# Mixer: the four chunks' decay differences of a head as one TensorE product

## What was changed

Each chunk gets three rows of its own on the j side: `of_j` holds three rows of constant 1 and then 3 x 4 rows of sums, 128 columns per head pair, row 3 + 3c + part holding chunk c's sums. On the i side `of_i` holds the three rows of sums and twelve constant rows, which are -1 in the columns of their own chunk and 0 elsewhere. One product of 15 rows and 512 columns then gives the differences of all four chunks. The copies into `of_j` are made per chunk.

```diff
-C_N = C_ONES + 2 * P
+C_BLOCKS = C_ONES + P // 2
+C_N = C_BLOCKS + T // 2
+CHUNKS_AT, D_ROWS = 3, 3 + 3 * NT
...
-    of_j = sb("m_of_j", [P, PAIRS, T], BF16)
+    of_j = sb("m_of_j", [P, PAIRS * T], BF16)
...
-    rest_done, rows_done = counted("rest_done", 2), counted("rows_done", 16 * 12)
+    rest_done, rows_done = counted("rest_done", 2), counted("rows_done", 16 * 6 * (1 + NT))
...
         for e in range(2):
-            for rows_of, at, source in ((of_i, NS * e + 3, C_ONES + P), (of_j, NS * e, C_ONES)):
-                sp.dma_start(rows_of[at:at + 3, :, :].rearrange("p a t -> p (a t)").bitcast(F32)
-                             .rearrange("p (a t) -> p a t", t=P),
-                             consts[0:3, source:source + P].unsqueeze(1)
-                             .broadcast_to([3, PAIRS * T // (2 * P), P])).then_inc(ones_done, 16)
+            at = NS * e
+            sp.dma_start(of_i[at + CHUNKS_AT:at + D_ROWS, :, :].rearrange("p a t -> p (a t)").bitcast(F32)
+                         .rearrange("p (a t) -> p a t", t=T // 2),
+                         consts[0:D_ROWS - CHUNKS_AT, C_BLOCKS:C_N].unsqueeze(1)
+                         .broadcast_to([D_ROWS - CHUNKS_AT, PAIRS, T // 2])).then_inc(ones_done, 16)
+            sp.dma_start(of_j[at:at + CHUNKS_AT, 0:PAIRS * P].bitcast(F32).rearrange("p (a t) -> p a t", t=P // 2),
+                         consts[0:CHUNKS_AT, C_ONES:C_BLOCKS].unsqueeze(1)
+                         .broadcast_to([CHUNKS_AT, PAIRS, P // 2])).then_inc(ones_done, 16)
...
                     sp.dma_start(of_i[at:at + 1, :, :], of).then_inc(rows_done[1], 16)
-                    sp.dma_start(of_j[at + 3:at + 4, :, :], of).then_inc(rows_done[1], 16)
+                    for c in range(NT):
+                        row = at + CHUNKS_AT + 3 * c
+                        sp.dma_start(of_j[row:row + 1, 0:PAIRS * P].rearrange("o (a t) -> o a t", t=P),
+                                     of[:, c * P:(c + 1) * P]).then_inc(rows_done[1], 16)
...
-                for c in range(NT):
-                    cols = slice(c * P, (c + 1) * P)
-                    for e in range(2):
-                        r, p = slice(NS * e, NS * e + 6), ORDER[2 * k + e] // 2
-                        mm = pe.matmul(psD[e][:, cols], of_j[r, p, cols], of_i[r, p, cols], start=True, stop=True)
-                        if c == NT - 1:
-                            mm.then_inc(diff_full[1], 1)
+                for e in range(2):
+                    r, p = slice(NS * e, NS * e + D_ROWS), ORDER[2 * k + e] // 2
+                    pe.matmul(psD[e][:, :], of_j[r, p * P:(p + 1) * P], of_i[r, p, :], start=True,
+                              stop=True).then_inc(diff_full[1], 1)
...
-    for at, two in ((0, 0x3F803F80), (P, 0xBF80BF80)):
-        c[:, C_ONES + at:C_ONES + at + P] = np.array(two, np.uint32).view(f)
+    c[:, C_ONES:C_BLOCKS] = np.array(0x3F803F80, np.uint32).view(f)
+    for t in range(NT):
+        at = C_BLOCKS + t * P // 2
+        c[3 * t:3 * t + 3, at:at + P // 2] = np.array(0xBF80BF80, np.uint32).view(f)
```

## What the kernel has to compute

```python
logA = einsum('hoc,bthc->btho', W_logA, x)[..., 0] + b_logA[:, 0]
cum  = cumsum(swapaxes(logA, 1, 2), axis=-1)          # (B, H, T)
diff = cum[..., :, None] - cum[..., None, :]          # i, j
A_ss = where(causal, exp(where(causal, diff, 0.0)), 0.0)
G = einsum('bihn,bjhn->bhij', Cm, Bm)
Y = einsum('bhij,bjhc->bihc', A_ss * G, X)
```

## The kernel as it stood

| | before |
|---|---|
| time, median of 3 | 1039.12 us |
| the profiled execution's own time | 1039.32 us |
| its span | 1037.6 us |
| mean granted TensorE clock | 0.97 |
| TensorE busy (matmul) | 964.1 us, 93% |
| VectorE busy | 827.6 us, 80% |
| ScalarE busy | 700.6 us, 68% |
| GpSimd busy | 645.2 us, 62% |
| row copies issued by SyncE (L278, L279) | 96, 8.0 KB each |

### One profiled run, no edit

The page is one execution under the profiler, slowest core; times in us unless marked ns, Lnnn a source line. Parts: engine busy times, 40 slices in busy tenths (PEclk is TensorE's granted clock), DMA queues, the critical chain, the costliest instruction groups (busy, mean ns, idle before and its releaser), DMA issues.

```text
span 1037.6 us, 28651 instructions
## 1 busy us (share of the span) xinstructions
PE 964.1 (93%) x10976; PEld 711.9 (69%) x10976; DVE 827.6 (80%) x1612; ACT 700.6 (68%) x1230; POOL 645.2 (62%) x508
## 2 busy tenths in 40 slices
PE   4999999999997779999999999999999999999976
PEld 2666666666676557687777776777777768777754
DVE  3577877867868888988888888888888888888742
ACT  4686677677673557686786776867867667678542
POOL 1433533633547677787787786877877768778710
PEclk9889989989988999999999999999999999999997
DMA  3400000000002110101010101010101111101000
GB/s 110 130 5 6 2 6 6 3 5 6 4 24 80 30 24 17 27 22 28 22 28 17 32 18 27 23 27 23 27 19 41 27 28 32 38 22 39 17 12 20
DMA packets 21009, 27.80 MB, mean 27 GB/s; under 512 B 3276, under 2 KB 13068, under 8 KB 20492
## 3 DMA queue, kind: packets, MB, share of 16 engines
q1 hardware_dynamic: 20876, 25.98, 9.9%
HBM read 8.18 MB, written 2.10 MB: 10 GB/s over the span
## 4 chain that ended last, share of the span: by engine, by line
PE 51%; POOL 13%; issue 12%; DVE 11%; ACT 9%; POOLq 0%; DVEq 0%; ACTq 0%
PE f_bank L1078 14%; PE m_G L453 5%; POOL f_ssq L1451 5%; PE f_bank L1227 5%; PE f_bank L1250 4%; PE f_bank L1120 4%; POOL f_rot L1455 3%; PE m_Y L339 3%; ACT m_CT L553 3%; DVE f_hT_rest L1492 2%; POOL f_rot L1442 2%; DVE m_AG L791 2%; PE f_bank L1212 2%; DVE f_ssq L1597 2%; PE f_bank L1106 2%
## 5 line engine op out<-in xcount | busy, mean ns | idle before, releaser
L1442 POOL TENSOR_TENSOR f_rot<-f_rot,f_by_sin 128x512 f32<-128x512 f32 x128 | 169.4, 1328 | 113.6 <-DVE f_by_sin L1590 113.6
L622 POOL TENSOR_SCALAR_AFFINE_SELECT m_AG<-m_AG 128x512 f32<-128x512 f32 x128 | 97.5, 783 | 160.5 <-DVE m_AG L791 160.3
L1451 POOL TENSOR_TENSOR f_ssq<-f_ssq,half_neg 128x16 f32<-128x16 f32 x64 | 187.5, 2930 | 5.3
L1455 POOL TENSOR_TENSOR f_rot<-f_rot,f_ssq 128x1024 f32<-128x1024 f32 x64 | 121.8, 1903 | 10.0 <-POOL f_ssq L1451 1.3
L791 DVE TENSOR_TENSOR m_AG<-m_G,m_decay 128x512 f32<-128x512 f32 x128 | 82.3, 684 | 50.6 <-PE m_G L453 47.9
L1643 DVE TENSOR_REDUCE f_top<-f_bank 128x4 f32<-128x512 f32 x128 | 87.7, 685 | 24.0 <-PE f_bank L1250 24.0
L1587 DVE TENSOR_TENSOR f_rot<-f_bank,f_cos 128x512 f32<-128x512 f32 x128 | 87.4, 683 | 18.7 <-ACT f_sq L1341 18.6
L1341 ACT ACTIVATE f_sq<-f_bank 128x512 f32<-128x512 f32 x128 | 75.8, 592 | 36.2 <-PE f_bank L1078 29.2
L1354 ACT ACTIVATE f_V_here<-f_bank 128x512 f32<-128x512 f32 x64 | 38.3, 598 | 87.4 <-PE f_bank L1078 87.4
L1078 PE MATMUL f_bank<-f_wqkv_first,f_hT_first 128*128 128x512 f32 x192 | 95.1, 495 | 0.0
L1645 DVE TENSOR_TENSOR f_less<-f_bank,f_top 128x512 f32<-128x512 f32 x128 | 88.5, 691 | 4.4
(11 more groups left out here) (168 smaller groups left out, 2424.0 us busy)
## 6 DMA issues: line engine op xcount, KB each, us to landing
f_V_prev<-f_V_here SPq DMA_DIRECT2D x112, 130.0 KB, 2.3
f_w<-wf SPq DMA_DIRECT2D x2, 1557.0 KB, 7.5
X<-x SPq DMA_DIRECT2D x8, 256.0 KB, 2.8
out<-X SPq DMA_DIRECT2D x8, 256.0 KB, 2.4
m_w_whole<-wm SPq DMA_DIRECT2D x1, 1096.0 KB, 7.1
m_of_i<-m_cum_parts SPq DMA_DIRECT2D x48, 8.0 KB
m_of_j<-m_cum_parts SPq DMA_DIRECT2D x48, 8.0 KB
const<-consts SPq DMA_DIRECT2D x1, 720.0 KB, 5.2
```

The source lines that it names most:

```text
L622: pool.affine_select(ag, ag, pattern=[[0, NT], [1, P]], compare_op=ALU.is_ge, fill=0.0, base=0, channel_multiplier=-1).then_inc(causal_don ...
L1442: pool.tensor_tensor(rot[:, u % 2, part], rot[:, u % 2, part], by_sin[:, part], ALU.add).then_inc(rot_done[0], 1)
L1451: pool.tensor_tensor(rnorm[:, :], ssq_c[:, :], half_neg[:, :], ALU.pow).then_inc(rnorm_done[0], 1)
L1455: pool.tensor_tensor(heads, heads, rnorm[:, :].unsqueeze(2).broadcast_to([P, 2 * HEADS, DH]), ALU.mult).then_inc(unit_done[0], 1)
```

## Forecast, written ahead of the run

The prediction took SyncE's serial queue of row copies, which TensorE's first differences await, as the bound. It summed 1039 + 96 (copies) - 4 (products) + 6 (half clock) = 1137 us, between 1098 and 1152.

## Timing with the edit

The edit cost 10.1% of the run time.

| | before | after |
|---|---|---|
| time, median of 4 runs each | 1037.75 us | 1143.47 us |
| ratio | | 1.1006, 95% interval 1.0973 to 1.1039 |
| span of the profiled execution | 1037.6 us | 1139.0 us |
| TensorE busy | 964.1 us, 93% | 976.5 us, 86% |
| mean granted TensorE clock | 0.970 | 0.931 |

The kernel became 10% slower, inside the predicted range. The median before differs from the 1039.12 us given ahead of the prediction, because a fourth run was added to those three. Sequence 2 (counted from 0) shows where the time went. The fence is the timeline of SyncE's issues and TensorE of the changed kernel (start us, length us, engine); it answers to the earlier trace rows, where twelve issues lie ahead of a difference.

A forecast was written before the change was run, and what follows sets the result against it.

The forecast's parts named there:

- The queue of copies: SyncE's row copies ahead of a sequence's first difference: already the wait that ends last, with TensorE idle 0.74 us.
- the first one's slack: First sequence: last copy landed by about 27.25 us, difference came at 28.87, so it pays 1.6 us less.
- A copy of 2 KB: SyncE's issues: if 2 KB costs the same as 8 KB, eighteen more add 12.2 us a sequence, 96 us in all.
- The path to no slowdown: SyncE's issue time goes by bytes: thirty copies 8.9 us against 8.2, kernel about 1037 us; chance within 0.5% 0.02.
- The middle case: SyncE's issue time of a smaller copy, the main doubt: at 0.45 us each, added time near 60 us.
- The products: TensorE's chain per step: 0.33 us falls to about 0.25, over perhaps two thirds of 64 steps some 4 us back.
- Half clock after the idle wait: TensorE idling 12 us may restart at half clock: under 1 us a sequence, 6 us in all.
- The sum: Whole kernel: 1039 + 96 for copies - 4 for products + 6 for clock = 1137 us.

## Looking back

### Why the prediction was right, and where its small terms missed

The main cause of the 10% is the number of DMA issues. SyncE issues the copies of the running sums one after the other, each 0.635 us long and 0.68 us from the next, and TensorE's first differences of a sequence wait for the last of them. With thirty issues per sequence instead of twelve, the time from the first cast of the sums to the first difference grew from 84.4 to 177.9 us over eight sequences. TensorE's idle time at its end grew from 2.9 to 95.5 us, because its projections cover a queue of twelve and not one of thirty. Shown from both sides: the old products with the new copies took 1143.62 us beside 1040.09 for the kernel before, a ratio of 1.0997 where the full change has 1.1006 (1143.47 against 1037.75 us), and the new products with twelve issues, which leave out three chunks' sums, took 1038.51 us beside 1037.31.

- The queue of copies was forecast as the wait that already ended last: right for six of the eight sequences. In the trace before, their first difference came 1.37 to 1.38 us after the last issue's end, with TensorE idle ahead of it (0.74 us in the sequence that was read). In the last sequence TensorE was busy until 0.15 us later, and the first one's slack was in the forecast. So nearly every further issue was paid in full.
- A copy of 2 KB was forecast to cost SyncE what one of 8 KB does, 18 x 0.68 = 12.2 us a sequence, 96 us in all less the first sequence's slack: right, 93.5 us measured. The term was 2.5 us large; from the end of the last issue to the first difference it took 1.15 us with 2 KB copies and 1.37 with 8 KB ones (about 1.7 us over eight sequences). The rest is that starts are not always 0.68 us apart, as the forecast had it "whatever the other engines do": single steps took up to 1.35 us before and 1.06 after, and what goes beyond 0.68 was 2.0 us before and 1.2 after. The first sequence paid 10.4 us; 10.6 were forecast.
- The path to no slowdown, issue time by bytes (0.16 us for 2 KB), did not occur: the median was 635 ns for both sizes. (That path also counted 8 us for the products, twice what the sum did.) The middle case, 0.45 us an issue, fell with it.
- The products were forecast to give back 4 us, from 0.33 to 0.25 us a step over two thirds of 64 steps (by its own figures 3.4 us; no row gave the 0.25): this term missed. Two products of 512 columns hold TensorE's chain for 0.32 us, and with the products changed alone the ratio was 1.0007 (0.9988 to 1.0025), where 4 us less would be 0.996. Six matmuls and six weight loads fewer per step bought nothing; in either form each half of the rows streams 512 columns per step.
- Half clock after the idle wait was forecast at 6 us: the right mechanism, somewhat small. The stretches from a sequence's first to last difference grew by 7.4 us (169.9 to 177.3), and their mean granted clock fell from 0.91 to 0.85. With TensorE kept busy on products nobody reads during the same wait, they were 169.2 us at 0.90 and the kernel took 1132.61 us. The whole worth of the busy wait by the medians is 10.9 us; with the old products and the new copies these stretches grew by 11.9 us, at a clock of 0.81. One profiled execution stands for each kernel, and what the clock takes differs between executions.
- The sum was 96 - 4 + 6 = 98 us. Between the two profiled executions (1039.32 and 1140.85 us) it was 101.5: 93.5 for the wait, nothing for the products, 7.4 for the stretches behind it. So the sum came close in part by luck: the gain that did not come (4 us) and the clock term that was small (1.4 us) were partly offset by the large term of the copies (2.5 us). The medians lie 105.7 us apart. The other 4 us are that the profiled execution before lies 1.6 us above its median and that of the changed kernel, the shortest of its four, 2.6 us below. No trace shows the longer runs, but they have the lower mean granted clock: 0.931 at 1140.85 us, 0.930 at 1141.31, 0.922 at 1145.64, 0.918 at 1148.21.

The Trainium skill, "DMA: Bandwidth & Descriptors", section "Issuing engines are not separate DMA queues", says that the time a sequencer takes to start a DMA is usually small relative to the DMA itself. This case's traces differ: one start is 0.635 us beside a landing of 1.15 to 1.37 us, and as the starts are in series while the landings overlap, thirty starts took 20.4 to 20.9 us and the landings added 1.15. No run here issues these copies from a second engine. The same page, section "Anatomy of one DMA — SWDGE (gpsimd) path", says of DMAs issued by GpSimd that completion, not setup, makes up most of a single transfer's fixed cost. The copies here are issued by SyncE, and no run shows GpSimd's; for one SyncE copy alone the larger part lies behind the issue too (1.37 us against 0.64), but in a row of thirty the issues add up and the landing is paid once.

### What to carry to other kernels

When a change rearranges operands, count the DMA issues it needs before the instructions it saves, and look whether the queue of issues ends just ahead of a wait: an issue cost the same here for 2 KB and 8 KB, and fusing eight short matmuls into two with the same streamed columns was worth nothing. The wait that left TensorE idle cost a second time afterwards, in clock: here 7 to 10% of the damage (7.4 of 101.4 us in the profiled executions, 10.9 of 105.7 by the medians with and without the busy wait).

### What the runs showed of the hardware

- SyncE's time per SBUF-to-SBUF copy was 634 to 635 ns (minimum and median) for 8 pieces of 1 KB and for 8 pieces of 256 B, and 669 ns for 32 pieces of 256 B: estimated from these two, 1.4 ns more for each further piece (34 ns over 24).
- From the end of the last issue to the idle TensorE's matmul that waited: 1.15 to 1.18 us for 2 KB in 8 pieces, 1.37 us for 8 KB in 8, 1.43 us for 8 KB in 32. For 2 KB it was 1.15 us behind twelve issues as behind thirty.
- Two products of 15 rows and 512 columns in different halves of the rows took the chain 0.32 us, eight of 6 rows and 128 columns 0.33 us; at half clock both took 0.54 us.
- Over a stretch of 13.7 us with TensorE busy for 11.6 us, and idle for 2.07 us of it shortly before the end, the granted clock was 1.00, and it still fell to 0.53 in the 3.3 us after it, where TensorE was busy throughout.
